# Row transposes of the softmax maxima moved beside the value rounds, with the max pass one step further ahead

### Which function is being tuned?

```python
def _L0_attn_ref(x, Wq, Wk, Wv, Wo):          # 32 query heads, 8 key/value heads, head size 16, t = 1024
    q = (x @ Wq).reshape(b, t, N_HEADS, HEAD_DIM).transpose(0, 2, 1, 3)
    ...
    q = _apply_rope(q, cos, sin)
    k = _apply_rope(k, cos, sin)
    ...
    scores = jnp.einsum('bhqd,bhkd->bhqk', q, k_h) / math.sqrt(HEAD_DIM)
    scores = jnp.where(causal[None, None], jnp.finfo(scores.dtype).min, scores)
    attn = jax.nn.softmax(scores, axis=-1)
    ctx = jnp.einsum('bhqk,bhkd->bhqd', attn, v_h)
    ...
    return ctx @ Wo

xn = _layernorm(x, axis=-1)
s = _L0_attn_ref(xn, L0_attn_Wq, L0_attn_Wk, L0_attn_Wv, L0_attn_Wo)
g = _silu(_L0_ffn_ref(xn, L0_ffn_weight))     # xn times a ternary-quantised 512x512 weight
return x + s * g
```

### What does the change do?

After the steps are sorted, every "row" step is given a new time: that of the value round nearest to 0.5 after the row's own time, less a few thousandths, so that it stands just ahead of that round. The value rounds of neighbouring groups count as well. SLACK goes from 0.75 to 1.75, so that all max, split and row times, before the rows are moved, are 1.0 earlier against scores and values. No instruction is added or removed.

```diff
-SLACK = 0.75
+SLACK = 1.75
 LEAD = GROUP_TIME - BLOCK_START[-1] + ROW_LAG[-1] + SLACK
...
-    return sorted(steps, key=lambda x: x[0])
+    return beside_values(sorted(steps, key=lambda x: x[0]))
+
+
+def beside_values(steps):
+
+    rounds = [at + GROUP_TIME * dg for dg in (-3, -2, -1, 0, 1) for at, kind, _ in steps if kind == "value"]
+
+    def moved(at, kind, args):
+        if kind == "row":
+            at = min(rounds, key=lambda r: abs(r - ROW_SHIFT - at)) - 0.001 * (NT - args[0])
+        return at, kind, args
+
+    return sorted((moved(*step) for step in steps), key=lambda x: x[0])
+
+
+ROW_SHIFT = 0.5
 STEPS = attention_steps()
```

### Where does the old version spend its time?

How to read it: one execution, slowest core, us unless ns; L and a number is a source line. 1 busy time by engine, 2 the same in 40 slices (tenths; PEclk the granted TensorE clock), 3 DMA queues, 4 the chain that set the end, 5 groups by cost and what they waited for, 6 DMA issues and landing times.

```text
span 443.8 us, 10067 instructions
## 1 busy us (share of the span) xinstructions
PE 402.4 (91%) x2512; PEld 172.8 (39%) x2512; DVE 314.5 (71%) x868; ACT 261.0 (59%) x539; POOL 153.0 (34%) x440
## 2 busy tenths in 40 slices
PE   0969799999998899999999999999999999989985
PEld 0546555445542333333333333333333333334331
DVE  6798786767657678778778787787787788434355
ACT  1244355532534787787787786786786786852220
POOL 7054253423111524514524524524523523400110
PEclk9999899999998999999999999999999999999998
DMA  8400000000003000000000000000000000001002
GB/s 280 157 0 2 0 1 0 3 1 1 1 0 95 2 0 2 3 1 1 0 0 0 0 0 0 0 0 0 0 0 0 0 0 0 2 1 71 24 0 96
DMA packets 5255, 8.28 MB, mean 19 GB/s; under 512 B 368, under 2 KB 1648, under 8 KB 5232
## 3 DMA queue, kind: packets, MB, share of 16 engines
q1 hardware_dynamic: 3888, 7.34, 4.7%
q10 hardware_dynamic: 1344, 0.66, 0.5%
HBM read 5.90 MB, written 2.10 MB: 18 GB/s over the span
## 4 chain that ended last, share of the span: by engine, by line
PE 76%; DVE 14%; issue 5%; ACT 2%; POOL 1%; DMA 1%; DVEq 0%; POOLq 0%
PE bank L960 17%; PE bank L945 16%; PE bank L895 15%; PE bank L821 7%; PE bank L991 6%; PE bank L845 6%; PE bank L916 4%; PE bank L866 3%; DVE xn L636 1%; DVE parts L711 1%; DVE w_qkv L670 1%; DVE xnT L768 1%; PE bank L980 1%; ACT probs L610 1%; PE bank L801 1%
## 5 line engine op out<-in xcount | busy, mean ns | idle before, releaser
L610 ACT ACTIVATE probs<-bank 128x512 f32<-128x512 f32 (+3 forms) x384 | 166.2, 493 | 76.9 <-PE bank L945 73.7
L895 PE MATMUL bank<-kst,qst 96*128 (+4 forms) x384 | 119.6, 330 | 7.3 <-DVE top L670 3.6
L945 PE MATMUL bank<-qst,kst 99*128 (+4 forms) x384 | 120.1, 334 | 1.8 <-ACT probs L610 0.7
L661 DVE TENSOR_REDUCE top<-bank 128x1 f32<-128x512 f32 x128 | 84.1, 686 | 22.2 <-PE bank L895 22.0
L960 PE MATMUL bank<-probs,v_grp 128*32 128x512 f32 (+3 forms) x768 | 82.4, 497 | 1.7 <-POOL probs L505 0.9
L670 DVE CUSTOM_DVE_ANT_0 w_qkv<-bank,causal,top 128x384 f32<-128x384 f32 (+3 forms) x120 | 63.7, 557 | 14.7 <-PE bank L895 12.1
L945 PEld LDWEIGHTS bank<-qst,kst 99*128 (+1 forms) x384 | 34.8, 97 | 91.4 <-issue 46.0
L505 POOL TENSOR_SCALAR_AFFINE_SELECT probs<-probs 128x512 f32<-128x512 f32 x64 | 41.0, 641 | 72.4 <-ACT probs L610 72.2
L670 DVE CUSTOM_DVE_ANT_0 w_qkv<-bank,causal 128x128 f32<-128x128 f32 (+3 forms) x112 | 51.4, 489 | 18.6 <-PE bank L895 11.7
L895 PEld LDWEIGHTS bank<-kst,qst 96*128 (+1 forms) x384 | 37.4, 98 | 51.2 <-issue 29.3
L460 POOL TENSOR_SCALAR top_parts<-top 128x4 bf16<-128x4 f32 x64 | 15.3, 239 | 118.8 <-DVE top L670 118.8
(11 more groups left out here) (72 smaller groups left out, 372.9 us busy)
## 6 DMA issues: line engine op xcount, KB each, us to landing
x_sb<-L_attn_x SPq DMA_DIRECT2D x8, 256.0 KB, 9.5
out<-x_sb SPq DMA_DIRECT2D x8, 256.0 KB, 2.0
w_qkv<-L_attn_Wq SPq DMA_DIRECT2D x1, 1024.0 KB, 8.1
probs<-L_ffn_weight SPq DMA_DIRECT2D x1, 1024.0 KB, 10.5
w_linT<-L_attn_Wo SPq DMA_DIRECT2D x1, 1024.0 KB, 5.3
w_qkv<-L_attn_Wk ACTq DMA_DIRECT2D x1, 256.0 KB, 4.0
w_qkv<-L_attn_Wv ACTq DMA_DIRECT2D x1, 256.0 KB, 6.1
cos_sb<-rope_cos ACTq DMA_DIRECT2D x1, 64.0 KB, 6.5
```

The costliest lines, as they stand in the source:

```text
L610: act.activation(probs[:, i % PROBS, j, 512 - w:512], bank[:, SCORE_BANKS[(i * HG + j) % 3], 0:w], ACT.Exp, scale=SM_SCALE).then_inc(exp_d ...
L661: dve.tensor_reduce(to, bank[:, b, :], AX.X, ALU.max).then_inc(max_taken, 1)
L895: pe.matmul(bank[:, b, 0:n * P], q_rows(KS, g, j, s), k_rows(KS, g, half * SPAN, n), start=True, stop=True).then_inc(max_scored, 1)
L945: pe.matmul(bank[:, SCORE_BANKS[i % 3], 0:w], k_rows(KM, g, kt), q_rows(KM, g, j, SPAN * (b + 1) - w // P, w // P), start=True, stop=True) ...
```

### What were the times without the change?

| what | before |
|---|---|
| median of 3 runs | 446.17 us |
| span of the profiled execution | 443.8 us |
| PE busy | 402.4 us (91%) |
| DVE busy | 314.5 us (71%) |
| ACT busy | 261.0 us (59%) |
| POOL busy | 153.0 us (34%) |
| PE's share of the chain that ended last | 76% |
| L916, the row transposes | 256, mean 219 ns |
| L960, the value matmuls | 768, mean 497 ns |

### Faster or slower?

Run time went up by 6.2%.

| | before | after |
|---|---|---|
| median of the runs | 446.09 us (4 runs, 443.48 to 446.21) | 472.06 us (4 runs, 471.19 to 476.02) |
| ratio, 95% interval | 1 | 1.0623 (1.0579 to 1.0668) |
| span of the profiled execution | 443.8 us | 470.6 us |
| PE busy | 402.4 us (91%) | 406.0 us (86%) |
| DVE busy | 314.5 us (71%) | 312.2 us (66%) |

The kernel became 26 us slower. The instructions are the same, and no engine is much busier (TensorE 3.6 us, with more of its time at half clock); TensorE stands idle more. The kernel before is not at full clock throughout either: the clock row of its page has an 8 in the 5th, the 13th and the last of its 40 slices, and the trace has stretches of 3.4 us at half clock at 31.2, 51.7, 140.4 and 434.0 us.

A forecast was written before the change was run, and what follows sets the result against it. The prediction took TensorE, issuing almost without a gap in attention, as the bound. Gains of 14 us, stalls of 21 us and 4 us won back gave -14 + 21 - 4 = +3 us: 449 us, range 440 to 457.

The forecast's parts named there:

- The gain: TensorE in attention: 9.8 us from rows beside value rounds, tile 3's 2.6 us wait, some 2 us slow issue; about 14 us.
- The 4 us of stalls won back: TensorE's stalls at the rows of tiles 4 and 5: some 4 us returns because the other engines catch up meanwhile.
- The stall at tile 5: Tile 5's row on TensorE, 2.7 units after its last max score, waits for its split: 1.1 us or so per group.
- Slower, by a row ahead of its split: Two rows per group move ahead of their splits and TensorE stands: 21 us over seven groups; chance of slower 0.62.
- a stand of 1.9 us per group: TensorE at tile 4's row near 261.4, its split ending near 263.4: it stands about 1.9 us in each group.
- The saving of a row beside a round: A row among narrow value tiles avoids two tile-shape changes: about 0.2 us each, 49 rows, 9.8 us.
- The 2.6 us that tile 3's row waited for the divided block: Tile 3's row on TensorE moves 2.3 units later, so its wait of 2.6 us goes.

### Why the prediction missed: the side was right, the size was not

The main cause first. Attention on TensorE runs in groups of four heads, and in each group GpSimd splits the softmax maxima of a query tile before TensorE turns them into rows. The change took the kernel from 446.09 to 472.06 us because two steps came to stand in the wrong order in fixed, in-order lists of work. On TensorE, the transposes of the maxima of query tile 4 stood ahead of the moment when GpSimd has them ready, and TensorE stood idle for 1.29 us in each of seven groups; moved one value round later alone, the kernel took 453.32 us. On GpSimd, the causal mask of key tile 6 stood behind the split of tile 6's maxima, which waits for VectorE; put ahead of it alone, the kernel took 462.03 us. With both put right it took 444.24 us, where the kernel before took 444.70 us on the same chip.

By the traces one group adds up. It takes 33.96 us before and 33.85 us after the change with three steps put right (the rows of tiles 4 and 5 one value round later, the mask ahead of the split). The row of tile 5 ahead of its split adds 0.28, the row of tile 4 adds 1.67, and the mask behind the split adds 1.44, together 37.24 against 37.20 measured.

The prediction forecast +3 us, and these steps of it failed. The gain was put at 14 us and is 2.2. The mask stood at nothing and cost 10.0. The clock stood at nothing and cost 3.4 in the profiled run. The 4 us of stalls won back were not won back. All four make the forecast too low. The stall at tile 5 errs the other way: it was put at some 7.7 us in all, and the runs give 1.4 to 2.0.

- **Slower, by a row ahead of its split: right.** The prediction read from the list that the rows of tiles 4 and 5 move ahead of their splits and gave tile 4 a stand of 1.9 us per group. The trace has TensorE idle for 1.29 us, 1.67 us from the row before to this one, and the group became 1.67 us shorter when it was moved away. One line was read wrongly: the way from tile 4's last max score to the end of its split was taken as 2.38 us, from the max score at 261.54 in the trace before. That one is tile 5's first. Tile 4's last started at 260.92, and the way is 3.00 us. The 1.9 us did not use this number, only the end of the split.
- **What the stand does to the clock: left out.** Seven times 1.67 is 11.7 us, yet moving that row gave back 18.7 us. In the profiled run of the changed kernel the granted clock fell from 1.00 to 0.50 in the middle of one such stand and stayed there for some 10 us, 3.4 us lost in that group alone. Another 3.9 us of the difference lie ahead of the first of these groups, where the two kernels do the same work in the same order: one trace has 10.2 us at half clock there and the other none. That part does not come from the stand: with the earlier max pass alone, where no row stands ahead of its split, the trace has the same 10.2 us there. Why the clock fell there in some executions and not in others stays open. The other way round, with the mask alone put right the clock fell at four of the seven stands or just behind, and the group with the longest fall took 39.08 us against 35.76. What a stand costs through the clock thus varies from run to run: 3.4 us in the profiled run of the change.
- **The mask: missed altogether.** The prediction followed only the rows. But the new value of SLACK moves every max, split and row step by one unit, past whatever stands in between on each engine. One crossing was dear: split of tile 6 from 40.49 to 39.49, past the mask at 40.27. It cost 10.0 us (472.06 to 462.03), or 1.44 us in each of seven groups. The Trainium skill, in "PSUM — Partial Sum Buffer", section "Engine vs sequencer instructions", says that the queues of ScalarE, VectorE and GpSimd are strict first in, first out; the trace agrees, since the mask began only at 287.79, right behind the split, while the exponentials that it works on had ended at 286.29.
- **The row of tile 5: over-sized.** 1.1 us per group was forecast, from about 1.1 us of TensorE's work between the tile's last max score and its row against some 2.3 us that the split needs. With it moved too, the time went from 444.24 to 442.81 us, 0.2 to 0.3 us per group, and the two intervals overlap. In the changed kernel TensorE waits 0.37 us there. The step that failed is the 1.1 us of work: TensorE reached the row 2.70 us after that max score, since a value round of 1.00 us, three scores and three more max scores stand between, and the split ended after 3.02 us. It is not that the stand at tile 4 lets VectorE catch up, as with that stand taken away the wait at tile 5 is 0.25 us and no longer.
- **The saving of a row beside a round: right in size, wrong in what it is worth.** About 0.2 us per row was forecast and 0.40 - 0.18 = 0.22 us was measured. The 2.6 us that tile 3's row waited for the divided block went, as forecast. The Trainium skill, in "TensorEngine Tiling (Array Packing)", section "Key Properties", says that changing the tiling mode, and not just the tile, drains TensorE; the trace agrees as far as the row between two scores loses some 0.2 us that the row beside a narrow-tiled round does not. But the sum took 14 us of gains, on the claim that TensorE issues almost without a gap. With the rows beside the rounds and the max pass left where it was, the kernel gained 2.2 us (442.24 against 444.48). The weight loads show where the rest went: those of the max scores waited 10.9 us for VectorE instead of 1.2. TensorE was 231.1 us busy in 240, and still not the only limit; per group its busy time fell by 0.9 us and its idle time rose by 0.6 us. That the waits for VectorE and ScalarE are the whole reason is argued from the trace; no run took them away.
- **Part of the stalls won back: wrong.** 4 us were credited for the other engines catching up. The two repairs gave back 27.8 us together (472.06 to 444.24), and in the groups 3.07 of the 3.24 us lost; nothing of the stalls had been absorbed.

So +3 us was the sum of a gain more than six times too large, one stall about right, one about four to five times too large, and two costs that were not seen. The side was right by more than luck, since the stall at tile 4 that it rests on is there and about of the size said.

### What carries over to other kernels?

Where every engine works through a fixed list, a shift of one kind of step is a change of order on every engine that has that kind: list each pair that changes places, and for each ask what the step now in front waits for and who waits for the step behind. A saving on the busiest engine is worth what its feeders and drainers let through, so look at the weight loads' waits too, where a nearly busy engine hides them. Two changes tied together should be tried apart: here one was worth -2.2 us and the other +14.8 us, and together they cost 26 us, since the row of tile 4 gets ahead of its split only with both.

### What the chip showed that was not expected

- The three-row transposes and the 32-column value matmuls run in among one another (starts 266.89, 266.91 and 266.95), and a row costs 0.18 us in a round against 0.40 us between two full-width scores.
- A stand of 1.67 us from one row to the next can cost more than itself: in one of seven groups of the profiled run the granted clock went from 1.00 to 0.50 during it and came back some 10 us later, and the two value rounds with the scores around them took 10.02 us instead of 6.62. In the other six groups the same stand left the clock at full; with the mask alone put right, it fell at four of seven.
- One mask step held back by a split cost 1.44 us per group, 0.4 us more than the round's own delay of 1.05 us; what held TensorE in the stretch behind it stays open.
